# Merging two pair sums of the softmax denominators on GpSimd

### Which function is being tuned?

```python
scores = jnp.einsum('bhqd,bhkd->bhqk', q, k) / np.sqrt(HD).astype(np.float32)
scores = jnp.where(attn_mask[:, None, None, :], scores, -jnp.inf)
attn = jax.nn.softmax(scores, axis=-1)
out = jnp.einsum('bhqk,bhkd->bhqd', attn, v)
out = out.transpose(0, 2, 1, 3).reshape(x.shape[0], x.shape[1], H)
x = residual + out @ wo + bo
...
```

### Which lines change?

Per unit, GpSimd adds the third pair's sums (in `psum2` buffer 0) to the fourth pair's (in buffer 1), again in two halves: the first half behind the adds of the fourth pair, the second half between the two halves of the fifth pair. TensorE leaves the third pair's group out and sums the merged one in the fourth pair's place. The counts of the semaphores follow.

```diff
@@ -821,6 +821,27 @@
 
         RECIPROCAL_AT = 27
         MULTIPLY_AFTER = 5
+        MERGED = 3
+        SUMS = [j for j in range(PAIRS) if j != MERGED - 1]
+        ADDS = 2 * PAIRS + 2
+
+
+        def added(j, half):
+
+            return 2 * j + half + 1 + (0 if j <= MERGED else half + 1 if j == MERGED + 1 else 2)
+
+        def merged(half):
+
+            return 2 * MERGED + 3 + 2 * half
+
+        def adds_of(j, half):
+
+            return added(j, half) if j >= 0 else added(j + PAIRS, half) - ADDS
+
+        def sums_before(j):
+
+            return sum(i < j for i in SUMS)
+
         kst = sb("kst", [P, 2, GH, S], F16)
         qst = sb("qst", [P, NSLOT, GH, CH], F16)
         vst = sb("vst", [P, 2, KT, GH * HD])
@@ -859,8 +880,8 @@
         scores_ready = sem("scores_ready", "tensor", GH * KT)
         probs_ready = sem("probs_ready", "scalar", GH * KT)
         probs_used = sem("probs_used", "tensor", KT - LAG)
-        sums_ready = sem("sums_ready", "gpsimd", 2 * PAIRS)
-        sums_used = sem("sums_used", "tensor", PAIRS - LAG)
+        sums_ready = sem("sums_ready", "gpsimd", ADDS)
+        sums_used = sem("sums_used", "tensor", len(SUMS) - LAG)
         out_copied = sem("out_copied")
         sums_stored = sem("sums_stored")
         sums_parted = sem("sums_parted")
@@ -984,10 +1005,25 @@
                         heads = slice(2 * hp, 2 * hp + 2)
                         k = 2 * j
 
-                        pool.wait_ge(sums_used, PAIRS * unit + j - 1)
+                        pool.wait_ge(sums_used, len(SUMS) * unit + (sums_before(j - 1) if j else -1))
+                        if j == MERGED + 1:
+                            if hp == 1:
+                                merge_pairs(unit, hp)
+
+                            pool.wait_ge(sums_ready, ADDS * unit + merged(hp))
                         pool.wait_ge(probs_ready, GH * (KT * unit + k + 1) + 2 * hp + 2)
                         pool.tensor_tensor(psum2[:, j % 2, heads, :], probs[:, k % NSLOT, heads, :],
                                            probs[:, (k + 1) % NSLOT, heads, :], ALU.add).then_inc(sums_ready, 1)
+
+                    if j == MERGED:
+                        merge_pairs(unit, 0)
+
+                def merge_pairs(unit, hp):
+
+                    heads = slice(2 * hp, 2 * hp + 2)
+                    pool.wait_ge(sums_ready, ADDS * unit + added(MERGED, hp))
+                    pool.tensor_tensor(psum2[:, MERGED % 2, heads, :], psum2[:, MERGED % 2, heads, :],
+                                       psum2[:, (MERGED - 1) % 2, heads, :], ALU.add).then_inc(sums_ready, 1)
 
                 def split_low(before, par):
 
@@ -1025,7 +1061,7 @@
                     act.activation(o_sb[:, :], o_ps[:, :], ACT.Copy, scale=keep["sc"][:, C_SO:C_SO + 1]).then_inc(out_copied, 1)
 
                 def copy_sums(before):
-                    act.wait_ge(sums_used, PAIRS * (before + 1))
+                    act.wait_ge(sums_used, len(SUMS) * (before + 1))
 
                     act.wait_ge(sums_stored, 16 * before)
                     act.activation(l_sb[:, :], l_ps[:, :], ACT.Copy).then_inc(out_copied, 1)
@@ -1048,7 +1084,7 @@
                                     act.wait_ge(probs_used, KT * unit + kt - NSLOT + 1)
                                 if hd % 2 == 0 and kt % 2 == 0:
 
-                                    act.wait_ge(sums_ready, 2 * (PAIRS * unit + kt // 2 - NSLOT // 2) + hd // 2 + 1)
+                                    act.wait_ge(sums_ready, ADDS * unit + adds_of(kt // 2 - NSLOT // 2, hd // 2))
                                 act.activation(probs[:, kt % NSLOT, hd, :], st_ps[:, n % RING, :], ACT.Exp,
                                                scale=keep["sc"][:, C_ALPHA:C_ALPHA + 1]).then_inc(probs_ready, 1)
                             if kt == LAG - 1:
@@ -1192,13 +1228,15 @@
 
                 def sums(unit, j):
 
-                    if j == 0:
+                    if j not in SUMS:
+                        return
+                    if j == SUMS[0]:
 
                         pe.wait_ge(out_copied, 2 * unit)
-                    pe.wait_ge(sums_ready, 2 * (PAIRS * unit + j + 1))
+                    pe.wait_ge(sums_ready, ADDS * unit + (merged(1) if j == MERGED else added(j, 1)))
                     for hd in range(GH):
                         mm = pe.matmul(l_ps[hd * HD:(hd + 1) * HD, :], ones[:, :], psum2[:, j % 2, hd, :],
-                                       start=j == 0, stop=j == PAIRS - 1)
+                                       start=j == SUMS[0], stop=j == PAIRS - 1)
                     mm.then_inc(sums_used, 1)
 
                 def before_or_now(step, unit, u, it, n, per_unit):
```

### What did one profiled run look like?

How to read it: one execution, slowest core, us unless ns; L and a number is a source line. 1 busy time by engine, 2 the same in 40 slices (tenths; PEclk the granted TensorE clock), 3 DMA queues, 4 the chain that set the end, 5 groups by cost and what they waited for, 6 DMA issues and landing times. The chain is left out here.

```text
span 2889.3 us, 77124 instructions
## 1 busy us (share of the span) xinstructions
PE 2706.8 (94%) x27921; PEld 1191.4 (41%) x27921; DVE 1938.1 (67%) x3278; ACT 1667.2 (58%) x2643; POOL 1644.0 (57%) x843
## 2 busy tenths in 40 slices
PE   5767868999999999999999999999779999999999
PEld 4333422433434543345333354433334444444444
DVE  5889958888887888888888878888632332233221
ACT  2334421888887888888888878888631232123212
POOL 1648650888887887877888878888721022102210
PEclk9989985999999999999999999999989999999999
DMA  6434321201102002002011020020011011101100
GB/s 231 163 111 157 115 93 43 56 24 40 36 25 55 23 19 61 19 26 56 25 42 33 25 55 25 18 61 19 25 60 43 2 44 44 44 1 44 44 15 15
DMA packets 118696, 147.44 MB, mean 51 GB/s; under 512 B 20626, under 2 KB 85266, under 8 KB 117054
## 3 DMA queue, kind: packets, MB, share of 16 engines
q1 hardware_dynamic: 117758, 141.64, 16.0%
q10 hardware_dynamic: 580, 0.86, 0.1%
HBM read 99.43 MB, written 42.75 MB: 49 GB/s over the span
## 5 line engine op out<-in xcount | busy, mean ns | idle before, releaser
L1077 DVE TENSOR_REDUCE block_max<-max_ps 128x1 f32<-128x512 f32 x2128 | 1346.7, 685 | 268.6 <-PE max_ps L1134 258.1
L1052 ACT ACTIVATE probs<-st_ps,sc 128x512 f32<-128x512 f32 x2048 | 1268.7, 686 | 333.7 <-PE st_ps L1174 327.8
L989 POOL TENSOR_TENSOR psum<-probs 128x1024 f32<-128x1024 f32 x512 | 1205.5, 2376 | 366.7 <-PE l_ps L1200 366.7
L1134 PE MATMUL max_ps<-kst,qst 97*32 97x512 f16 x8512 | 859.6, 389 | 20.9 <-DMA kst<-mask_add 20.4
L1174 PE MATMUL st_ps<-qst,kst 99*32 99x512 f16 x8192 | 813.3, 380 | 12.8 <-issue 9.9
L1189 PE MATMUL o_ps<-probs,vst 128*32 128x512 f32 x4112 | 535.3, 592 | 0.0
L1134 PEld LDWEIGHTS max_ps<-kst,qst 97*32 97x32 f16 x8512 | 244.9, 97 | 443.6 <-DVE block_max L1077 282.1
L1174 PEld LDWEIGHTS st_ps<-qst,kst 99*32 99x32 f16 x8192 | 234.4, 96 | 375.3 <-ACT probs L1052 150.6
L1369 PE MATMUL u_ps<-hC,w 128*128 128x512 f16 x1536 | 333.6, 379 | 1.3 <-POOL hC L1501 0.7
L1379 PE MATMUL y_ps<-w,gh 128*128 128x512 f16 x1536 | 334.0, 379 | 0.0
L1501 POOL TENSOR_TENSOR hC<-hfC,hC 128x512 f16<-128x512 f32 x32 | 36.0, 1160 | 476.4 <-ACT hC L1455 476.4
(11 more groups left out here) (117 smaller groups left out, 1711.4 us busy)
## 6 DMA issues: line engine op xcount, KB each, us to landing
raw<-in_L_cond_ff_w SPq DMA_DIRECT2D x16, 1024.0 KB, 5.8
kst<-k_hi SPq DMA_DIRECT2D x18, 512.0 KB
vst<-v SPq DMA_DIRECT2D x9, 1024.0 KB, 11.3
qst<-q_hi SPq DMA_DIRECT2D x68, 128.0 KB, 2.8
inv_sum<-inverses SPq DMA_DIRECT2D x132, 64.0 KB, 2.0
xs<-in_x SPq DMA_DIRECT2D x8, 1024.0 KB, 7.9
v<-vt SPq DMA_DIRECT2D x8, 1024.0 KB, 5.0
xsC<-in_x SPq DMA_DIRECT2D x8, 1024.0 KB, 8.2
```

Of the source, the lines that this page charges most:

```text
L989: pool.tensor_tensor(psum2[:, j % 2, heads, :], probs[:, k % NSLOT, heads, :], probs[:, (k + 1) % NSLOT, heads, :], ALU.add).then_inc(sums ...
L1052: act.activation(probs[:, kt % NSLOT, hd, :], st_ps[:, n % RING, :], ACT.Exp, scale=keep["sc"][:, C_ALPHA:C_ALPHA + 1]).then_inc(probs_rea ...
L1077: dve.reduce_max(block_max[:, par, j // NQ, j % NQ:j % NQ + 1], max_ps[:, slot, :], AX.X).then_inc(max_used, 1)
L1134: mm = pe.matmul(max_ps[c:c + HD, use % RING, :], qst[0:rows, u % NSLOT, hd, qt * P + c:qt * P + c + HD], kst[0:rows, u // NQ % 2, hd, kc ...
```

### How long did it take before?

| what | value |
|---|---|
| median time, three runs | 2896.06 us (2895.15 to 2896.18) |
| the profiled execution's own time | 2891.41 us |
| its span | 2889.3 us |
| mean granted clock of TensorE | 0.967 |
| TensorE (PE) busy | 2706.8 us, 94% |
| VectorE (DVE) busy | 1938.1 us, 67% |
| ScalarE (ACT) busy | 1667.2 us, 58% |
| GpSimd (POOL) busy | 1644.0 us, 57% |

### What was expected?

TensorE sets the pace in attention, but locally waits for GpSimd's five adds: about 1.85 us waited less 0.86 saved is 1.0 us lost per unit, 32 us over 32 units, giving 2928 us, range 2917 to 2938.

### Faster or slower?

Change in run time: +1.2%.

The changed kernel takes 2929.22 us (median of four runs, 2927.95 to 2934.47) against 2895.84 us beside it, a ratio of 1.0119 (95% interval 1.0101 to 1.0137). It is 33.4 us, or 1.2%, slower. The profiled executions' spans are 2889.3 us before and 2926.0 us after; the mean granted clock of TensorE is 0.967 and 0.965.

The account below looks back on a forecast made before the run.

Parts of the forecast that it names:

- What one sum group is worth: TensorE, attention stage: one sum group removed per unit saves 0.86 us, 28 us over 32 units.
- the assumption that VectorE and ScalarE can follow the shortened steps: Their 5.1 and 5.0 us per step stay below the shortened 5.21 us; any lateness hides in TensorE's wait.
- The chain: GpSimd, second pair's sum to merged sum: five adds in a row, 13.05 us plus about 0.1; before, 12.15 us.
- The 0.1 us: Estimated semaphore time, added to the 13.05 us of GpSimd's start and five adds before the merged sum.
- Whether the chain sets the pace: Before the merged sum, TensorE, with 11.29 us of own work, waits for GpSimd about 1.85 us per unit.
- Whether it is the order or the load: GpSimd's two added half-size adds per unit, each about 2.37 us, fit its 11.5 us idle on average, not locally.
- Whether GpSimd catches up: After the merged sum, GpSimd's slack of 1.35 us per pair covers its lateness without touching the exponentials.
- The sum: Over 32 units: 1.85 us waited against 0.86 saved, net loss 1.0 us each, 32 us; 2928 us in all.
- The strongest way to the other side: Merges short or early enough that TensorE's sum never waits: 28 us saved, 2868 us; chance of faster 0.05.

### Why the prediction came true

**The cause.** The change is slower because the merged sum group of each unit must wait for GpSimd. From the second pair's group, which frees the buffer, to the merged group GpSimd has five half-size adds to run one after another, and that takes 13.24 us in the median where the two groups stood 12.15 us apart before. TensorE itself now has only 11.34 us of work there, so it stands idle for 1.9 us to save 0.8.

**What one sum group is worth.** Forecast: 0.86 us per unit, 28 us in all, all of it on TensorE's path. With the group and the merges both left out, the kernel took 2868.85 us against 2897.72, 28.9 us less. A usual unit became 0.81 us shorter. This held, and so did the assumption that VectorE and ScalarE can follow the shortened steps.

**The chain.** Forecast: 1.25 us to the start of GpSimd plus 5 x 2.36 us plus an estimated 0.1 us for semaphores, 13.15 us. One unit of the trace shows 13.29: the adds took 2.36 to 2.40 us, an add that waits for the merge just before it on GpSimd itself started 0.17 us behind its end, and TensorE's group started 0.06 us behind the second merge. The 0.1 us had been set without a measured wait behind it; these two make 0.23 us. The two halves of a pair, 128x2048 elements in all, took 4.75 us here. The Trainium skill, GPSIMD Engine Reference, section "Elementwise — side-by-side cycle accounting", gives 4497 ns for a `tensor_tensor` add with N = 2048 in float32; the trace is near it, 4.75 us for the two instructions.

**Whether the chain sets the pace.** Forecast: the wait for GpSimd, not the work of TensorE, fixes this stretch. With the third pair's group put back on TensorE beside the merges, the kernel took 2925.10 us: 0.86 us more work in each unit and no more time, as a unit took 50.03 us with that group and 50.04 without it. The longest wait for the merge fell from 1.8 to 0.9 us.

**Whether it is the order or the load.** With the same number of adds and merges on GpSimd, but the second merge behind the fifth pair's adds and off the merged group's chain, a usual unit took 48.12 us, as without merges (48.10), and the kernel 2884.53 us. Without merges the kernel took 2868.85 us; the 15.7 us between the two lie in four other units and have no shown cause. So the merges as load cost a usual unit nothing; there it is their place that costs.

**Whether GpSimd catches up.** Forecast: yes, without holding the exponentials. The trace after shows GpSimd with idle time again ahead of the last pair of the unit, and TensorE as the only engine that the exponentials wait for to any extent worth naming (366.2 us of 371.6).

**The sum.** Forecast 32 x 1.0 = 32 us, 2928 us, range 2917 to 2938. Measured 33.4 us, 2929.22 us. A usual unit grew by 1.13 us, not by 1.0, which makes 36 us and matches the two profiled spans (36.7 us apart); the term that was too small is the semaphore time in the chain, set at 0.1 us. The unit was thus forecast some 12% too small, and that the total came within 1.2 us of the measured time is in part luck. The prediction also took all steps of a unit as 6.07 us; the one with the transpose takes 6.40, before and after alike, so it drops out.

**The strongest way to the other side** was that the merged group would never wait, 2868 us. The run without merges shows that this was the right price, and the 1.76 us wait in the trace shows that the condition did not hold. Moving both merges ahead of the fifth pair removes that wait and leaves nothing out of the sums, but the kernel then took 2892.89 us, since ScalarE then waits for the fifth pair's adds, whose tiles it overwrites (0.83 and 1.05 us in one unit), and TensorE's step behind the merged group became 0.49 us longer. Of the 28.9 us about 4.8 are kept.

**Left open.** Each kernel has units in which TensorE waits before a score matmul for nothing that the profile names: six times before the change (9.9 us) and three times with the group and the merges left out (7.3 us), but eleven times in the changed kernel (20.3 us) and ten times with the second merge later (19.9 us). The ten belong to the 15.7 us between the kernel without merges and that with the second one later. In the changed kernel eight of the eleven fall where TensorE would otherwise have waited for the merge, and both kernels spend 18 to 19 us beyond 32 usual units. What makes them more frequent was not tried.

### What carries over to other kernels?

Work moved to an engine that is busy for only 57% of the time can still lengthen the kernel. Follow the chain from the event that frees a buffer to the instruction that needs the result, and compare it with what the leading engine has to do in between. Taking work off the leading engine shortens that second time too, so the same change leaves less time for the helper's chain to hide in. When an added step is moved out of one chain, look at the next consumer of the delayed result, here the ring of probability tiles, before counting on the whole gain.

### What did the runs show of the hardware?

An add on GpSimd that waits for the semaphore of the merge just before it on the same engine starts 0.16 to 0.17 us behind that merge's end, where adds and merges that wait for nothing so recent follow without a gap. In the kernel with the second merge later, that merge waits for the add just before it and starts only 0.08 us behind its end (1213.87 + 4.69 = 1218.56, start at 1218.64). What makes the difference was not tried.

Short stops of TensorE were sometimes followed by a lower clock and sometimes not, whatever it had waited for. In the kernel with the second merge later, TensorE stood idle for 2.24 us before a score matmul, with no named cause, while keys and values were loaded, and the granted clock in the stretch behind it was low (stretch: us, busy us of PE, PEld, DVE, ACT, POOL, then clock, DMA share and GB/s):

```profile
711.00:718.00 7.00, 7.00 (x111) 3.32 (x103) 6.41 (x11) 6.32 (x11) 6.54 (x4) 1.00 0.99 218
718.00:722.00 4.00, 1.76 (x20) 0.87 (x17) 1.73 (x3) 1.49 (x3) 4.00 (x2) 0.89 1.12 245
722.00:726.00 4.00, 4.00 (x45) 2.73 (x40) 1.66 (x4) 1.57 (x3) 2.93 (x3) 0.68 0.17 44
726.00:730.00 4.00, 4.00 (x61) 2.05 (x54) 3.67 (x8) 3.54 (x6) 4.00 (x2) 1.00 0.00 0
```

A clock of 0.68 is the mean of a stretch partly at 1.2 and partly at 2.4 GHz. That unit took 52.4 us instead of 48.1: the wait and, for most of the rest, the slow matmuls behind it. In the changed kernel a wait without a named cause of 2.25 us, before 1708.40, was followed by matmuls at full clock, and so was the 1.76 us wait for the merge in the unit shown above:

```profile
1708.40:1712.40 4.00, 4.00 (x60) 2.10 (x64) 3.08 (x5) 3.25 (x6) 3.74 (x3) 1.00 0.04 10
1235.66:1244.23 8.57, 6.81 (x97) 2.57 (x93) 5.95 (x12) 5.21 (x9) 8.41 (x4) 1.00 0.02 3
```

Of the 26 waits for the merge, one was followed by the lower clock, that of the last unit, though it was no longer than a usual one:

```profile
2096.45 1.57 PE L1238 MATMUL l_ps<-psum,ones 128*32 128x512 f32 x8 [1.76 <-POOL psum L1025]
...
2096.90:2100.30 3.40, 3.40 (x32) 1.36 (x28) 1.23 (x2) 1.40 (x3) 3.40 (x2) 0.50 0.00 0
```

These 3.40 us at 1.2 GHz are an estimated 1.7 us of lost time, half of the stretch; that unit took 51.8 us instead of 50.04. So in a usual unit the loss of the change is the wait alone, and the clock adds to it in one unit.
